# LoRA B spreads, first-chunk load order, down's waits and the next dense pair in an adapted FFN kernel

**Trace summary.** How to read it: one execution, slowest core, us unless ns; L and a number is a source line. 1 busy time by engine, 2 the same in 40 slices (tenths; PEclk the granted TensorE clock), 3 DMA queues, 4 the chain that set the end, 5 groups by cost and what they waited for, 6 DMA issues and landing times.

```text
span 1104.1 us, 24895 instructions
## 1 busy us (share of the span) xinstructions
PE 1040.1 (94%) x9403; PEld 736.4 (67%) x9462; DVE 593.3 (54%) x1255; ACT 374.1 (34%) x496; POOL 125.5 (11%) x102
## 2 busy tenths in 40 slices
PE   6679798999999999999999999999999999999986
PEld 5637566486776858677685867768586776858633
DVE  5743555647374464737446473644647364463445
ACT  4545346124051422405142240514224051422345
POOL 2201102011010101101010110101011010101100
PEclk9888899999999999999999999999999999999999
DMA  9998576354353436334343633534363353433211
GB/s 310 304 284 262 173 220 179 91 153 137 97 153 96 111 122 167 122 97 153 95 111 122 167 122 94 156 96 112 122 167 122 95 153 97 112 122 90 46 39 38
DMA packets 139317, 151.96 MB, mean 138 GB/s; under 512 B 71921, under 2 KB 111602, under 8 KB 137362
## 3 DMA queue, kind: packets, MB, share of 16 engines
q1 hardware_dynamic: 122386, 121.33, 38.7%
q10 hardware_dynamic: 16896, 30.16, 8.2%
HBM read 88.90 MB, written 8.39 MB: 88 GB/s over the span
## 4 chain that ended last, share of the span: by engine, by line
issue 74%; POOL 9%; PE 9%; DVE 3%; DMA 2%; ACT 1%; SPq 1%; POOLq 0%; ACTq 0%
POOL act_area L1391 9%; DMA w_area<-in_a_gu_all 1%; PE ps_o L671 1%; PE ps_o L672 1%; PE ps_o L675 1%; PE ps_u L706 1%; DMA qhT_area<-in_a_d_all 1%; PE ps_u L570 1%; PE ps_g L568 1%; DVE wd_both L1066 0%; DVE small L1170 0%; PE ps_g L517 0%; PE ps_u L518 0%; PE ps_g L518 0%; PE ps_g L519 0%
## 5 line engine op out<-in xcount | busy, mean ns | idle before, releaser
L1391 POOL TENSOR_TENSOR act_area<-gact,act_area 128x512 f16<-128x512 f32 x96 | 119.7, 1247 | 908.5 <-DVE act_area L1157 908.5
L671 PE MATMUL ps_o<-wd_both,act_area 128*128 128x512 f16 (+1 forms) x352 | 135.4, 385 | 18.8 <-POOL act_area L1391 18.8
L517 PE MATMUL ps_g<-x_hi,wg_hi 128*128 128x256 f16 (+1 forms) x508 | 140.4, 276 | 12.5 <-DVE wg_lo L1066 8.8
L518 PE MATMUL ps_g<-x_lo,wg_hi 128*128 128x256 f16 (+1 forms) x508 | 140.3, 276 | 0.0
L519 PE MATMUL ps_g<-x_hi,wg_lo 128*128 128x256 f16 (+1 forms) x508 | 140.3, 276 | 0.0
L517 PE MATMUL ps_u<-x_hi,wu_hi 128*128 128x256 f16 (+1 forms) x508 | 139.2, 274 | 0.0
L518 PE MATMUL ps_u<-x_lo,wu_hi 128*128 128x256 f16 (+1 forms) x508 | 139.0, 274 | 0.0
L519 PE MATMUL ps_u<-x_hi,wu_lo 128*128 128x256 f16 (+1 forms) x508 | 139.0, 274 | 0.0
L675 PE MATMUL ps_o<-wd_both,act_area 128*128 128x512 f16 (+1 forms) x352 | 135.0, 384 | 0.0
L672 PE MATMUL ps_o<-wd_both,act_area 128*128 128x512 f16 (+1 forms) x352 | 135.0, 383 | 0.0
L1154 DVE SCALAR_TENSOR_TENSOR gact<-ps_u,gact 128x512 f32<-128x512 f32 x64 | 43.9, 685 | 164.4 <-ACT gact L879 164.4
(11 more groups left out here) (190 smaller groups left out, 2290.4 us busy)
## 6 DMA issues: line engine op xcount, KB each, us to landing
b_raw<-in_b_all SPq DMA_DIRECT2D x120, 204.0 KB, 4.0
b_gu<-b_hi SPq DMA_DIRECT2D x120, 172.0 KB, 2.6
qhT_area<-in_a_d_all SPq DMA_DIRECT2D x128, 88.0 KB, 2.1
b_gu<-b_lo SPq DMA_DIRECT2D x60, 172.0 KB, 2.1
x_stage<-in_xc SPq DMA_DIRECT2D x16, 512.0 KB, 3.6
xres<-in_x SPq DMA_DIRECT2D x30, 256.0 KB, 2.8
out<-xres SPq DMA_DIRECT2D x30, 256.0 KB, 2.1
x_stage<-in_a_gu_all SPq DMA_DIRECT2D x112, 64.0 KB, 2.8
```

What stands on the lines that cost most here:

```text
L517: pe.matmul(psum_out, l_hi, r_hi, start=first, stop=False)
L518: pe.matmul(psum_out, l_hi, r_lo, start=False, stop=False)
L671: pe.matmul(o, hi, w_hi, start=(k == 0), stop=False)
L1391: nc.gpsimd.tensor_tensor(act_lo[0:M, 2 * p:2 * p + n].rearrange("p a n -> p (a n)"), gact[0:M, p % 2, 0:n].rearrange("p a n -> p (a n)"), ...
```

**Old kernel.**

- median of 3 runs: 1105.07 us (1104.33 to 1107.84)
- profiled execution: 1105.97 us, span 1104.1 us
- TensorE matmul busy: 1040.1 us, 94% of the span
- VectorE / ScalarE / GpSimd busy: 593.3 / 374.1 / 125.5 us
- mean granted TensorE clock: 0.987
- moved by DMA: 151.96 MB, 138 GB/s

**Computes.**

```python
def lora_add(base, inp, A, B):   # one expert per group of 32 rows
    t = jnp.einsum('bri,bni->bnr', A[idx], inp)
    return base + jnp.einsum('bor,bnr->bno', B[idx], t) * 0.5
gate = lora_add(x @ W_gate.T, x, A_gate, B_gate)      # x: 128 x 32 x 512, F = 1376
up   = lora_add(x @ W_up.T, x, A_up, B_up)
act  = silu(gate) * up
c    = lora_add(act @ W_down.T, act, A_down, B_down)
# BitLinear FFN: weight_quant (ternary, by mean |w|), activation_quant (8 bit, by row)
g = bitlinear(c, w_gate); u = bitlinear(c, w_up)
out = x + bitlinear(square(relu(g)) * u, w_down)
```

**Change tried.**

- Each lane of B is spread by one transfer instead of four; the `b_d` spreads of chunk 0 are issued with its `b_gu` spreads, and semaphore counts follow.
- ScalarE issues six weight pieces at the start, then alternates issues and conversions; a small Silu stands ahead of them, and A's conversion comes earlier. The halves of W_down are made after pairs 2 and 4, not after pairs 0, 1 and 2.
- In chunk 0 the LoRA products stand by readiness between the dense ones, and t_d of the first half has a PSUM bank of its own.
- In chunks 0 and 1 `down` waits for `act_lo` pair by pair; the dense products of pair 0 of the next chunk are issued around the transposes of t_d and the LoRA part of down.
- The |w| sums of chunk 1 are placed between its pairs, the scales and roundings after its last pair. Four pieces stay in place after their sum (the |w| values go elsewhere) and are rounded first, without a second load.

```diff
-        ps_td = [ps_g[0], ps_g[1]]
         ps_x = psum("ps_x", [P, 512], F32)
+        def ps_td(s, first=False):
+            return ps_t if first and s == 0 else ps_g[s]
...
+        LEFT = [max(k for k in range(2 * NP) if k % SLOTS == j) - NP for j in range(HERE)]
+        assert LEFT[0] >= 0 and LEFT == list(range(LEFT[0], LEFT[0] + HERE))
+        THIRD = LEFT + [n for n in range(NP) if n not in LEFT]
+        place = {n: at for at, n in enumerate(THIRD)}
         def slot_of(rnd, n):
-            return n % HERE if rnd == 2 else (rnd * NP + n) % SLOTS
+            return place[n] % HERE if rnd == 2 else (rnd * NP + n) % SLOTS
         def arrivals(rnd, n):
             j = slot_of(rnd, n)
             if rnd < 2:
                 return (rnd * NP + n) // SLOTS + 1
-            return (2 * NP - 1 - j) // SLOTS + 1 + n // HERE + 1
+            return (2 * NP - 1 - j) // SLOTS + 1 + place[n] // HERE
         def slot_mem(j):
             if j < HERE:
@@ -324,7 +334,8 @@
             return 1 + next(i for i, (w, t, cnt) in enumerate(PIECES) if w == mat and t <= m < t + cnt)
         def w3_for(b):
-            return max(piece_for(mat, (BLOCKS[b][1] - 1) // P) for mat in "gu")
+            return 1 + max(place[n] for n, (w, t, cnt) in enumerate(PIECES) if w in "gu" and t * P < BLOCKS[b][1])
...
-        SECOND_STEPS = [("p", n, n % 3) for n in range(PAIRS)]
+        SECOND_STEPS = [("p", n, (0, 1, 2, 0, 1, 3)[n]) for n in range(PAIRS)]
...
-        ABS_BEFORE, ABS_FIRST = 5, 8
-        ROUND_AFTER = [(), (), (), (), (0, 1), (2, 3)]
-        ROUND_LATER = [(4, 5, 6, 7, 8), (9, 10, 11, 12)]
-        ROUND_THIRD = [(13, 14), (15, 16), (17, 18), (19,), (), ()]
+        ABS_FIRST = 10
+        ABS_SECOND = [(10, 11, 12, 13), (14, 15, 16), (17, 18, 19), (), (), ()]
+        ROUND_LATER = [THIRD[0:2], THIRD[2:6], THIRD[6:10]]
+        ROUND_THIRD = [THIRD[10:12], THIRD[12:14], THIRD[14:16], THIRD[16:20], (), ()]
...
             def spread_b_gu(slots, half, arrived=s_bgu, c0=0, c1=B_GU):
                 for slot in slots:
-                    for g in range(GRP):
-                        sp.dma_start(b_gu[slot:P:LANES, g, c0:c1],
-                                     half[g:P:GRP, c0:c1]).then_inc(arrived, 16)
+                    sp.dma_start(b_gu[slot:P:LANES, :, c0:c1], half[:, c0:c1]).then_inc(arrived, 16)
             def spread_b_d(slots, half):
                 for slot in slots:
-                    for g in range(GRP):
-                        sp.dma_start(b_d[slot:P:LANES, g, :],
-                                     half[g:P:GRP, B_GU:B_ALL]).then_inc(s_bd, 16)
+                    sp.dma_start(b_d[slot:P:LANES, :, :], half[:, B_GU:B_ALL]).then_inc(s_bd, 16)
...
             spread_b_gu((0, 2), b_hi, s_bgu, B_RANGES[0][1], B_GU)
+            spread_b_d((0, 2), b_hi)
             sp.wait_ge(s_blo, 2)
             spread_b_gu((1,), b_lo, s_bgu, B_RANGES[0][1], B_GU)
+            spread_b_d((1,), b_lo)
             sp.wait_ge(s_xlo, 1)
             load_x(1)
             expert = experts(1)
             sp.wait_ge(s_agu_lo, 1)
             gather_a_gu(expert, a_gu_first)
             gather_b(expert)
-            spread_b_d((0, 2), b_hi)
-            spread_b_d((1,), b_lo)
...
+            def dense_tile(m, c, bank, lora, first=False):
+                M = P if m < KF - 1 else FL
+                half = (m % 2) * CH
+                if first:
+                    pe.wait_ge(s_free, piece_for("gu"[c], m))
+                w_hi, w_lo = [gu_tile((wg, wu)[c][h], m) for h in range(2)]
+                for k in range(KH):
+                    split_products(banks[bank][c][0:M, half:half + CH], w_hi[:, k, :], w_lo[:, k, :],
+                                   x_hi[:, k, :], x_lo[:, k, :], k == 0 and (lora or m % 2 == 0), False)
+            def lora_tile(m, c, bank, last):
+                M = P if m < KF - 1 else FL
+                half = (m % 2) * CH
+                col = b_col(c, m)
+                for g in range(GRP):
+                    mm = pe.matmul(banks[bank][c][0:M, half + g * TG:half + (g + 1) * TG],
+                                   b_gu[0:LR, g, col:col + M], tst_gu[:, g // 2, c, g % 2, :],
+                                   start=False, stop=(g == GRP - 1 and last))
+                return mm
...
             def first_gate_up():
-                def dense(n):
-                    gate_up_pair(n, FIRST_STEPS[n][2], lora=False, first=True)
-                def lora(n):
-                    gate_up_pair(n, FIRST_STEPS[n][2], dense=False)
+                at = [bank for _, _, bank in FIRST_STEPS]
                 pe.wait_ge(s_xhi, 1)
                 pe.wait_ge(s_xlo, 1)
-                dense(0)
-                dense(1)
+                dense_pair(0, at[0], first=True)
+                dense_pair(1, at[1], first=True)
                 lora_a(0)
-                dense(2)
+                dense_pair(2, at[2], first=True)
                 pe.wait_ge(s_const, 32)
                 turn_t_gu(0)
                 pe.wait_ge(s_tst, 1)
-                dense(3)
-                pe.wait_ge(s_bgu_first, 16 * GRP * SLOT)
+                dense_tile(6, 0, at[3], False, first=True)
+                dense_tile(6, 1, at[3], False, first=True)
+                pe.wait_ge(s_bgu_first, 16 * SLOT)
                 for n in range(3):
-                    lora(n)
-                for n in (4, 5):
-                    pe.wait_ge(s_act, n - 3)
-                    dense(n)
-                pe.wait_ge(s_bgu, 16 * GRP * SLOT)
-                for n in range(3, PAIRS):
-                    lora(n)
+                    lora_pair(n, at[n])
+                dense_tile(7, 0, at[3], False, first=True)
+                dense_tile(7, 1, at[3], False, first=True)
+                pe.wait_ge(s_act, 1)
+                dense_pair(4, at[4], first=True)
+                pe.wait_ge(s_bgu, 16 * SLOT)
+                lora_pair(3, at[3])
+                lora_pair(4, at[4])
+                pe.wait_ge(s_act, 2)
+                dense_pair(5, at[5], first=True)
+                lora_pair(5, at[5])
             def second_gate_up():
-                for n in range(3):
+                pe.wait_ge(s_bgu, 2 * 16 * SLOT)
+                for _, n, bank in SECOND_STEPS:
+                    if n == 0:
+                        lora_pair(n, bank)
+                        continue
                     if n == 2:
                         pe.wait_ge(s_yr, TILES)
-                    gate_up_pair(n, SECOND_STEPS[n][2], lora=False)
-                pe.wait_ge(s_bgu, 2 * 16 * GRP * SLOT)
-                pe.wait_ge(s_tst, 2)
-                for n in range(3):
-                    gate_up_pair(n, SECOND_STEPS[n][2], dense=False)
-                for n in range(3, PAIRS):
-                    taken(1, "p", n - 3)
-                    gate_up_pair(n, SECOND_STEPS[n][2])
-                    if n == 3:
-                        pe.wait_ge(s_ones, 1)
-                        pe.wait_ge(s_wsum, 1)
-                        pe.matmul(ps_t[:, 0:3], ones[:, :], wsum3[:, :], start=True, stop=True).then_inc(s_wtot, 1)
+                    if n in (3, 4):
+                        taken(1, "p", n - 3)
+                    gate_up_pair(n, bank)
+                taken(1, "p", 3)
+                pe.wait_ge(s_ones, 1)
+                pe.wait_ge(s_wsum, 1)
+                pe.matmul(ps_u[0][:, 0:3], ones[:, :], wsum3[:, :], start=True, stop=True).then_inc(s_wtot, 1)
...
+                    if third and at == 0:
+                        lora_pair(n, bank)
...
                 if s == 0:
-                    pe.wait_ge(s_alo, PAIRS * (i + 1))
                     pe.wait_ge(s_ad_lo, i + 1)
                     if beside:
+                        pe.wait_ge(s_alo, PAIRS * (i + 1))
                         taken(i, "f", 3)
+                    else:
+                        pe.wait_ge(s_act, PAIRS * i + 4)
                 rows = slice(P * s, P * s + P)
-                t = ps_td[s][:, 0:TBAT * R]
+                t = ps_td(s, first)[:, 0:TBAT * R]
                 for k in range(KF):
                     K = P if k < KF - 1 else FL
+                    if s == 0 and not beside and k % 2 == 0:
+                        pe.wait_ge(s_alo, PAIRS * i + k // 2 + 1)
...
-                turn_t_d(i, (s_tst, NCH if last else i + 2))
-                if beside:
+                    turn_t_d(i, (s_tst, NCH if last else i + 2))
                     ffn_down(i - 1, 1)
-                down_lora(i)
+                    down_lora(i)
+                else:
+                    pe.wait_ge(s_texpd, TILES * i + 1)
+                    if second:
+                        pe.wait_ge(s_wk, 1)
+                    dense_tile(0, 0, 0, False)
+                    dense_tile(0, 1, 0, False)
+                    turn_t_d(i, (s_tst, i + 2))
+                    dense_tile(1, 0, 0, False)
+                    down_lora(i)
+                    dense_tile(1, 1, 0, False)
...
+                to = w
```

(209 more changed lines are left out.)

**After the run.** New time over old: 0.9867, so faster.

| | before | after |
|---|---|---|
| median | 1105.48 us (4 runs, 1104.33 to 1107.84) | 1091.34 us (4 runs, 1089.14 to 1092.28) |
| ratio | | 0.9867, 95% interval 0.9844 to 0.9889 |
| span of the profiled execution | 1104.1 us | 1087.3 us (device time 1089.14 us) |
| TensorE busy in it | 1040.1 us | 1036.6 us |
| the rest of the span | 64.0 us | 50.7 us |

The change makes the kernel 14.1 us faster by the medians. The profiled pair differs by more, 16.8 us: TensorE idles 13.3 us less, and its products take 3.5 us less, with a granted clock of 0.992 against 0.987.

A forecast was written before the change was run, and what follows sets the result against it. TensorE was taken as nearly full from 240 us on, so gains lay in the first two chunks' input waits and low clock: 12 us idle, 4 us clock, 2 us loads and transfers, -18 us to 1087 us, range 1077 to 1099.

The forecast's parts named there:

- The fewer transfers and the new order: Behind the first product: new order of loads and conversions and fewer B transfers give 2 us in 20 us, an estimate.
- Down's waits: First two chunks: down's waits for low halves, 16.1 us in three, are the largest holes; by pair, only the last chain shows.
- the 12 us of idle time: Three stretches in the first two chunks with 19.1 us of TensorE idle time, expected to fall by about 12 us.
- The next dense pair: At t_d's transposes: the next pair's dense products fill the wait for the next chunk's LoRA A rows, 7.7 us in two.
- The clock: Same three stretches, clocks 0.76, 0.83 and 0.83: 7.8 us at stake, 4 us expected to come back.
- The 8.8 us before the first product: Kernel start: TensorE's wait before its first product, 8.8 us, stays nearly whole.
- New waits: Later roundings delay t_d's rows and chunk 2's FFN, W_down's halves delay chunk 0's down: 23 us, 1110 us; slower 0.06.

**Why the prediction had the size nearly right and the cause wrong.**

The forecast was 1087 us, 18 us less, within 1077 to 1099; the time is 1091.34 us, 14.1 us less. The main cause is that each lane of B is spread by one transfer instead of four. With four transfers per lane in the changed kernel the time was 1108.2 us, 16.9 us more than the changed kernel and no better than the kernel before (ratio 1.0027, 1.0015 to 1.0039); with one transfer per lane as the only change to the kernel before it was 1096.92 us, 7.9 us less (ratio 0.9925, 0.9908 to 0.9943). The remaining 6 us are the rest of the change, and it gives them only on top of the single transfers. Of that rest the waits by pair, the next dense pair and the place of one conversion were tried; the order of the first loads and the place of the LoRA products in chunk 0 were not.

- **The fewer transfers and the new order were given 2 us.** This is the step that failed: the transfers alone gave 7.9 us, and 16.9 us were lost without them. The forecast looked at what TensorE's waits named, low halves and `tst_gu` (VectorE's copy of t for the next chunk's LoRA products), and not at the queue behind them. Before, SyncE issued spreads and gathers almost without a pause from 28 to 67 us, at 0.6 to 0.7 us each. The next chunk's B was converted only when the last `b_d` spread had landed, at 75.7 us; in the changed kernel that is at 59.0 us. Going back to four transfers moved the gather of B from 44.4 to 57.7 us, and ScalarE stood 13.0 us for it. How the single transfers give part of their gain only in chunks 1 and 2 (the lead was 3.3, 6.8 and 10.3 us at the end of the first three chunks when they were the only change) stays open.
- **Down's waits were called the largest holes, worth most of the 12 us of idle time.** The waits did fall, from 16.1 to 1.4 us. But waits by pair in chunk 0, alone in the kernel before, gave nothing (1106.41 us, ratio 1.0012, 0.9996 to 1.0028), since a lead of 3.8 us at the end of chunk 0 was down to 0.8 us at the end of chunk 1. In the changed kernel, waiting for all six halves again cost 7.7 us by the medians and 9.2 us by the ratios. So this part is worth about 8 us, on a condition that the forecast did not see.
- **The next dense pair was said to stand in the holes of 7.7 us ahead of t_d's transposes.** Those holes closed mainly because B came earlier: with one transfer per lane alone they were 2.9 us. With the pair moved back behind the LoRA part of down the time was 1090.27 us, no difference from 1091.34; the 3.5 us of waits that came back were waits saved later.
- **The clock was said to give 4 us back.** TensorE's products took 1036.6 instead of 1040.1 us, 3.5 us less, and the clock at 40 to 60 us rose from 0.76 to 1.00. This term was right in size. It is a balance: the clock of 0.83 at 80 to 100 and 120 to 140 us is gone too, but it is now 0.91 instead of 0.97 at 20 to 40 us, and 0.83 instead of 1.00 at 100 to 120 and at 160 to 180 us.
- **The 8.8 us before the first product were said to stay.** They did.
- **New waits were the way to the other side, at 23 us.** They came smaller and in part elsewhere: 6.7 us for the |w| sums at the end of chunk 1 and 5.3 us in chunk 2, with clocks of 0.83 in both stretches. The first has a cause in the change: ScalarE now converts A of chunk 2 after pair 1, stands 12.3 us for its gather, and the last sums and the later Silus come behind it. With that conversion put back after pair 4 the time was 1086.15 us, 5.2 us less by the medians and 6.1 us by the ratios; the result lay 4.3 us above the forecast, but the forecast had no term for this. The wait in chunk 2 stands behind the roundings, which are now later; that they cause it was read from the trace and not tried.

The sum of the forecast came near because two errors met: the transfers were taken too low, and the waits and the pair were taken as if each gave its part alone. That they nearly cancel is luck. In the profiled pair idle time fell by 13.3 us (64.0 to 50.7), where 14 were forecast.

The wait of ScalarE for the gather shows how the early conversion blocks the sums (start, length, instruction, and in brackets the idle time before it with what ended it):

```profile
100.63 1.06 ACT L868 ACTIVATE a_gu<-x_stage 128x1024 f16<-128x1024 f32 x1 [12.33 <-DMA x_stage<-in_a_gu_all]
101.59 1.04 ACT L909 ACTIVATE w_area<-w_area 128x1024 f32<-128x1024 f32 x1
102.54 0.18 ACT L909 ACTIVATION_READ_ACCUMULATOR w_area<-w_area 128x1 f32 x1
102.63 1.04 ACT L909 ACTIVATE w_area<-w_area 128x1024 f32<-128x1024 f32 x1
```

The sums (L909) read pieces that needed nothing of A; they stand behind it only by ScalarE's order.

The page "DMA: Bandwidth & Descriptors" of the Trainium skill, in "Issuing engines are not separate DMA queues", calls the time that a sequencer takes to start a transfer "usually small relative to the DMA itself". For one transfer the trace agrees in part: a spread of a quarter lane of `b_gu` took about 0.6 us to issue and landed, in the median, 2.1 to 2.6 us after. But dozens stood one behind another in one queue, and there the sum of the issues set when the gathers began; the measurement decides. The same page, in "Rules for kernel authors", advises to gather many small transfers into one large one, and names 64 KB as the size under which overhead leads. The 7.9 us bear the advice out, for transfers on both sides of that size: the four-fold spreads of chunk 0 were of 32, 76 and 96 KB, those of the later chunks of 32 and 172 KB.

**What to carry to other kernels.**

When the wait that a profile names ends with a conversion or a copy, follow it back to the queue that issued its data, and add up the issues that stand ahead of that transfer; with 0.6 us for each, twelve spreads are 7 us of every load behind them. In these kernels a wait taken away paid only if the next stage was ready: try each part of a change alone and undo each alone, since here the parts gave 0 and -7.9 us on one side and cost 7.7 and 16.9 us on the other. Where an engine works in the order of the program, put work that waits for a late gather behind work that has its data.

**What the hardware showed that was not expected.**

The issue time of a spread went by the transfer and not by its bytes. Eight spreads of 172 KB in the kernel before, and two of 688 KB in the changed kernel, both for chunk 1, stand in SyncE's queue as:

```profile
78.73 4.99 SPq L386 DMA_DIRECT2D b_gu<-b_hi  x8
```

```profile
61.98 1.25 SPq L397 DMA_DIRECT2D b_gu<-b_hi  x2
```

That is about 0.62 us each in both. It is no constant of all transfers: the eight gathers of B took 5.40 us before and 7.41 us in the changed kernel, 0.68 and 0.93 us each. A large spread took longer to land (4.8 us against 2.6 us in the median for `b_gu` from `b_hi`, 8.0 against 2.1 for `b_lo`), and TensorE waited 2.1 and 2.0 us for such spreads in chunks 0 and 1. The kernel was still faster, and the later chunks lost nothing by it: from the LoRA part of down of chunk 2 to the last store both kernels took 880.4 us.
